# Moving four more pairs per quarter from the folded to the batch form in a pairwise bilinear kernel

**Trace summary.** One profiled execution on the slowest core, in us unless ns is written; L12 is line 12 of the kernel. 1 busy time (PEld: TensorE's weight loads), 2 busy tenths in 40 slices (PEclk: granted clock), 3 DMA queues, 4 the chain that ended last, 5 costly groups with the idle time before them and its releaser, 6 DMA issues.

```text
span 889.9 us, 15317 instructions
## 1 busy us (share of the span) xinstructions
PE 880.6 (99%) x4616; PEld 330.4 (37%) x4616; DVE 846.8 (95%) x753; ACT 472.0 (53%) x3202; POOL 812.5 (91%) x352
## 2 busy tenths in 40 slices
PE   9999999999999999999999999999999999999996
PEld 4333333333333333333333334333333333333332
DVE  7999999999999999999999999999999999999995
ACT  1256665665225665656613557565551365755664
POOL 5999999898899998989899999898989998999985
PEclk9999999999999999999999999999999999999999
DMA  9843544355864344526585535443666544443411
GB/s 353 320 160 135 188 143 141 112 197 175 304 212 161 127 170 140 168 93 203 191 304 191 166 129 175 145 140 127 207 221 249 192 154 155 164 142 130 133 61 37
DMA packets 68482, 153.84 MB, mean 173 GB/s; under 512 B 10672, under 2 KB 10928, under 8 KB 68400
## 3 DMA queue, kind: packets, MB, share of 16 engines
q1 hardware_dynamic: 51264, 127.16, 42.4%
q10 hardware_dynamic: 17136, 25.70, 8.0%
HBM read 127.66 MB, written 25.17 MB: 172 GB/s over the span
## 4 chain that ended last, share of the span: by engine, by line
PE 97%; ACT 1%; POOL 1%; issue 0%; DVE 0%; POOLq 0%; ACTq 0%; DVEq 0%
PE ps L257 68%; PE ps L291 19%; PE ps L268 10%; ACT bprod L416 1%; POOL low L388 1%; PE ps L301 0%; POOLq L153 0%; DVE high L343 0%; ACT o_blk L403 0%; ACTq L405 0%; DVE bprod L343 0%; DVE low L343 0%; DVE zeros L325 0%; DVEq L342 0%
## 5 line engine op out<-in xcount | busy, mean ns | idle before, releaser
L388 POOL TENSOR_TENSOR low<-low,high 128x1024 f32<-128x1024 f32 x312 | 730.4, 2373 | 68.2 <-DVE high L343 67.6
L257 PE MATMUL ps<-moving,wT 64*128 64x512 f32 x2736 | 633.3, 599 | 0.8
L343 DVE TENSOR_TENSOR low<-ps,mult 128x1024 f32<-128x1024 f32 x312 | 378.1, 1212 | 17.3 <-PE ps L257 16.3
L416 ACT ACTIVATE bprod<-bprod 128x64 f32<-128x64 f32 x1536 | 368.8, 242 | 45.8 <-ACT o_blk L403 30.8
L257 PEld LDWEIGHTS ps<-moving,wT 64*128 64x128 f32 x2736 | 253.8, 186 | 367.3 <-issue 232.1
L343 DVE TENSOR_TENSOR high<-ps,mult 128x1024 f32<-128x1024 f32 x312 | 378.0, 1212 | 10.6 <-PE ps L257 10.5
L416 ACT ACTIVATION_READ_ACCUMULATOR bprod<-bprod 128x1 f32 x1536 | 287.8, 187 | 0.1
L403 ACT ACTIVATE o_blk<-ps 128x512 f32<-128x512 f32 x93 | 55.5, 597 | 319.2 <-PE ps L291 319.2
L291 PE MATMUL ps<-low,pick 128*32 128x512 f32 x1488 | 179.7, 598 | 0.5 <-POOL low L388 0.5
L343 DVE TENSOR_TENSOR bprod<-ps,x_nat 128x1024 f32<-128x1024 f32 x96 | 116.4, 1212 | 4.9 <-PE ps L268 4.9
L268 PE MATMUL ps<-wB,moving 64*128 64x512 f32 x384 | 100.7, 601 | 0.0
(11 more groups left out here) (6 smaller groups left out, 0.6 us busy)
## 6 DMA issues: line engine op xcount, KB each, us to landing
wT<-w SPq DMA_DIRECT2D x139, 320.0 KB, 3.0
xo<-xd SPq DMA_DIRECT2D x60, 512.0 KB, 4.4
out<-o_blk ACTq DMA_DIRECT2D x93, 256.0 KB, 2.1
moving<-xv SPq DMA_DIRECT2D x79, 256.0 KB, 4.7
mult<-xm SPq DMA_DIRECT2D x35, 512.0 KB, 5.5
wB<-wb SPq DMA_DIRECT2D x24, 256.0 KB, 3.3
x_nat<-xn SPq DMA_DIRECT2D x16, 256.0 KB, 6.6
out_b<-b_out ACTq DMA_DIRECT2D x24, 32.0 KB, 2.1
```

The source lines that it names most:

```text
L257: mm = pe.matmul(ps_slot(v)[:, u, :], wT[rows, g % WSLOTS, n % GROUP * P:n % GROUP * P + P], moving_of(ch, pairs[u])[rows, :], start=True, ...
L343: dve.tensor_tensor(to, ps_slot(v), by, ALU.mult).then_inc(prod_ready, 1)
L388: pool.tensor_tensor(low_of(j), low_of(j), high[:, FOLDS[j] % HIGH, :, :], ALU.add).then_inc(fold_ready, 1)
L416: act.activation(products, products, ACT.Copy, accum_out=b_out[:, n % 2, b, e:e + 1]).then_inc(reduced, 1)
```

**Old kernel.**

- median of three runs (lowest, highest): 891.15 us (891.01, 891.94)
- profiled execution: time, span: 891.75 us, 889.9 us
- TensorE (PE) busy: 880.6 us, 99%
- VectorE (DVE) busy: 846.8 us, 95%
- GpSimd (POOL) busy: 812.5 us, 91%
- ScalarE (ACT) busy: 472.0 us, 53%
- DMA: 153.84 MB, mean 173 GB/s
- granted TensorE clock: 0.999 of full

**Task.**

```python
# r_inputs: (2048, 40, 64), param: (64, 780, 64), 780 = 40 * 39 / 2 pairs i < j
p = inputs[:, rowidx]      # x_i
q = inputs[:, colidx]      # x_j
out = jnp.einsum('bie,fie,bif->bi', p, param, q)   # x_i^T W_ij x_j for each batch row and pair
return out[:, None, :]
```

**Change tried.** Ten instead of six pairs per quarter meet quads 0 and 1 as batch tiles; six pairs (5, 8, 11, 14, 16, 18) of the sixteen from 4 on stay with fold tiles. Fold tiles go from 312 to 280 in all, batch tiles from 96 to 160, and the own slots done by ScalarE and GpSimd from 36 to 44. The order of tiles in a quarter is made anew: batch and own tiles stand at even distances by slots. ScalarE may do four instead of three reductions after a slot, and what is left of them at the end is done ahead of the last groups of sums. Some buffers have one more place (`moving`, `low`, `high`), `x_nat` one less, and the scratch for dynamic DMA is given as 4096.

```diff
--- before.py
+++ after.py
@@ -30,23 +30,24 @@
 RING = 4
 GROUP = 5
 WSLOTS = 6
-MOVING = 13
+MOVING = 14
 MULT = 10
-LOW = 12
-HIGH = 4
+LOW = 13
+HIGH = 5
 BPROD = 3
 WB = 2
-XN = 6
+XN = 5
 TILES = 4
 LAG = 10
 OWN = 4
 WARM = 4
 OUTS = 3
 SPILL = 2
-REDUCE = 3
+REDUCE = 4
 BEHIND = 5
 
-BATCH_PAIRS = list(range(8, N // 2, 2))
+FOLD_PAIRS = [5, 8, 11, 14, 16, 18]
+BATCH_PAIRS = [a for a in range(4, N // 2) if a not in FOLD_PAIRS]
 NB = CH // P
 
 
@@ -56,18 +57,23 @@
             if m > 1 or 2 * q + a not in BATCH_PAIRS]
     batch = [("batch", a, b) for a in BATCH_PAIRS for b in range(NB)]
     own = [("own", d, k) for d in range(NQ // 2) for k in range(3)]
-    out = []
-    for i, tile in enumerate(fold):
-        out.append(tile)
-        if batch and 4 * i >= 48 + 11 * (24 - len(batch)):
-            out.append(batch.pop(0))
-        if len(own) > 2 and 5 * i >= 20 + 24 * (15 - len(own)):
-            out.append(own.pop(0))
-    assert not batch
-    return out + own
+    end = own[-2:]
+    slots = 2 * len(fold) + len(batch) + len(own)
+    due = [(6 + (slots - 16) * i / len(batch), tile) for i, tile in enumerate(batch)]
+    due += [(10 + (slots - 20) * i / len(own[:-2]), tile) for i, tile in enumerate(own[:-2])]
+    due.sort(key=lambda d: d[0])
+    out, at = [], 0
+    while fold or due:
+        if due and (not fold or at >= due[0][0]):
+            out.append(due.pop(0)[1])
+        else:
+            out.append(fold.pop(0))
+        at += 2 if out[-1][0] == "fold" else 1
+    return out + end
 
 
 CHUNK = chunk_tiles()
+FIRST_FOLD = [min(t[1] for t in CHUNK if t[0] == "fold" and t[2] == m) for m in range(NQ - 1)]
 NT = len(CHUNK)
 ALL = [(ch, t) for ch in range(CHUNKS) for t in CHUNK]
 KIND = [t[0] for _, t in ALL]
@@ -80,7 +86,7 @@
 FOLDS = [KIND[:j].count("fold") for j in range(len(ALL) + 1)]
 BATCHES = [KIND[:j].count("batch") for j in range(len(ALL) + 1)]
 BATCH_TILES = [j for j in range(len(ALL)) if KIND[j] == "batch"]
-SPILLED = [j for j, (_, (kind, d, k)) in enumerate(ALL) if kind == "own" and (k == 0 or k == 1 and d < 4)]
+SPILLED = [j for j, (_, (kind, d, k)) in enumerate(ALL) if kind == "own" and (k == 0 or k == 1 and d < 4 or k == 2 and d < 2)]
 SPILLED_SLOTS = [FIRST_SLOT[j] for j in SPILLED]
 SPILLS = [sum(i < j for i in SPILLED) for j in range(len(ALL) + 1)]
 
@@ -422,8 +428,15 @@
             act.dma_start(moving[:, 0, :], xv[0, PAIRS[0]]).then_inc(moving_ready[0], 16)
             act.dma_start(mult[:, 0, 1, :], xm[0, 0, :, 1, :]).then_inc(mult_ready[0], 16)
             edge, done = 0, 0
-            for what, k in ORDER + [("end", FIRST_SLOT[-1] + BEHIND)] * (16 * BPROD):
+            for p, (what, k) in enumerate(ORDER):
                 if what == "sums":
+                    if p == SLOT_AT[-1] + 1:
+                        while edge < 16 * len(BATCH_TILES):
+                            reduce_edge(edge // 16, edge % 16)
+                            edge += 1
+                        while done < CHUNKS * len(BATCH_PAIRS):
+                            store_batch(done)
+                            done += 1
                     out_sums(k)
                 elif k in SPILLED_SLOTS:
                     spill_slot(SPILLED_SLOTS.index(k))
@@ -455,7 +468,7 @@
                 n = mult_no(ch, q)
                 if n >= MULT:
                     pch, old = divmod(n - MULT, NQ - 1)
-                    end = tile_no(pch, ("fold", 2 * NQ - 1, old))
+                    end = tile_no(pch, ("fold", FOLD_PAIRS[-1] if old < 2 else 2 * NQ - 1, old))
                     sp.wait_ge(prod_ready, BY_DVE[LAST_SLOT[end] + 1])
                 if n == 0:
                     sp.dma_start(mult[:, 0, 0, :], xm[ch, q, :, 0, :]).then_inc(mult_first, 16)
@@ -503,7 +516,7 @@
                     if (ch, pair) not in seen:
                         load_moving(ch, pair)
                     seen.add((ch, pair))
-                if kind == "fold" and a == 2 * b + 2 + (b < 2 and 2 * b + 2 in BATCH_PAIRS):
+                if kind == "fold" and a == FIRST_FOLD[b]:
                     load_mult(ch, b)
                 if kind == "batch" and b == 0:
                     load_wb(ch, a)
@@ -553,7 +566,7 @@
                         w_in[W_NO[j] + k, rows, size * r:size * r + size] = block[:, size * k:size * k + size]
     w_in = np.ascontiguousarray(w_in.reshape(NGH, GROUP, P, P).transpose(0, 2, 1, 3).reshape(NGH, P, GROUP * P))
 
-    nc = bacc.Bacc("TRN2", target_bir_lowering=False, num_devices=1)
+    nc = bacc.Bacc("TRN2", target_bir_lowering=False, num_devices=1, dynamic_dma_scratch_size=4096)
     xv_ap = nc.dram_tensor("xv", xv_in.shape, F32, kind="ExternalInput").ap()
     xm_ap = nc.dram_tensor("xm", xm_in.shape, F32, kind="ExternalInput").ap()
     xn_ap = nc.dram_tensor("xn", xn_in.shape, F32, kind="ExternalInput").ap()
```

**Estimate beforehand.** VectorE and TensorE were taken to bound the kernel almost together: 832 + 49 = 881 us by VectorE, 844 + 31 = 875 by TensorE. The middle, a little lower for the even mixture, gave 877 us, range 869 to 890.

**Effect.** Change in run time: -1.6%.

The changed kernel took 877.12 us (876.72 to 877.58), the kernel before 891.08 us (890.93 to 891.94) beside it: ratio 0.984, 95% interval 0.982 to 0.986. The profiled execution has a span of 875.1 us, 14.8 less than before. Of all executions that stand behind this document one, of the run with short groups and six pairs, took 2895.63 us at a granted clock of 0.275 of full; all others had 0.997 or more, and only those are compared.

A forecast was written before the change was run, and what follows sets the result against it.

The forecast's parts named there:

- 15 us off TensorE: 32 fewer summed fold tiles remove 8 groups of sums at 1.86 us each, taking TensorE from 859 to 844 us.
- 8 products less, 9 us off VectorE: VectorE loses 8 products to ScalarE and GpSimd at 1.13 us each, going from 841 to 832 us.
- keep the gaps as they were: Each engine's time outside its own work stays unchanged: 49 us added for VectorE, 31 us for TensorE.
- VectorE's gaps: Start, end and waits between products: about 49 us between 841 us of products and the 889.9 us span.
- TensorE's 31 us: The 859 us of TensorE's slots and groups lie 31 us below the span; this was added to 844.
- 881 and 875: Spans forecast after the change: 832 + 49 = 881 us by VectorE, 844 + 31 = 875 us by TensorE.
- a little: The even mixture of tiles puts the forecast a little below the middle of 881 and 875, at 877 us.
- The danger on ScalarE: Reductions go from 1536 to 2560, busy time to 720 us; sums copies queue behind them; slower overall given 0.11.
- 0.3 us at each copy: Delay of each of 129 ScalarE copies would cost 39 us, about 900 us or more, unless the ring hides most.

**Why the time came out where it did.**

The change took the kernel from 891.1 to 877.1 us, ratio 0.984 (0.982 to 0.986); the forecast was 877, between 869 and 890. The direction was right and the time within the range. The sum behind it was not right in all terms, and that 877 was hit so closely was luck in part.

**Main cause, shown.** The largest part comes from the four more pairs per quarter in batch form. They take 8 of 93 groups of sums away (a group is the matmuls that sum four tiles over the partitions), 1.86 us of TensorE each. With 44 own slots done by ScalarE and GpSimd ("spilled") in both, ten pairs took 877.1 us and six pairs 883.4 (6.3 us less); with 36 such slots 880.4 and 886.2 (5.8 less). The way it works is TensorE's time in the groups: when each group was cut to half its length (1.00 us instead of 1.86 from its start to the next slot's, by leaving out the sums of two of its four tiles), ten pairs took 851.8 us and six pairs 852.6. From VectorE's first product to its last the two then took the same, 839.3 and 839.2 us, where they had been 5.5 us apart (863.9 and 869.4).

**"15 us off TensorE" was the right size for the engine and too big for the time.** The prediction took 8 x 1.86 = 15 us as TensorE's bound falling. Only about 6 us reached the time. TensorE and VectorE pace the kernel by turns. From the start of one group of sums to the next, a stretch of ten slots with no spilled slot took 11.31 us, ten products at VectorE's 1.131. A stretch of nine slots with a spilled one took 10.06 us, above the 9.05 us of its eight products, and ended in a wait of VectorE of 0.92 us. The whole trace goes the same way: 23 stretches of nine slots with one spilled took 9.94 us in the mean, near TensorE's 9.78 (1.86 and nine times 0.88), while 25 of nine with none took 10.09, near VectorE's 10.18. Work that leaves TensorE pays in stretches of the kind that TensorE paces.

**"8 products less, 9 us off VectorE" failed in the same way.** The eight more spilled slots gave 3.3 us with ten pairs (880.4 to 877.1) and 2.8 us with six (886.2 to 883.4). A spilled slot takes a product of 1.13 us from VectorE and leaves its 0.88 us of matmuls on TensorE. So it makes more stretches in which TensorE is the later one: VectorE's waits behind its first product rose by 5.3 and 5.5 us with the eight spills.

**The step that failed was to keep the gaps as they were.** The prediction put VectorE's gaps (49 us between its products' time and the span) and TensorE's 31 us on top of each engine's own work, and took the middle of 881 and 875. The gaps are no constant. Between the first product and the last, VectorE's waits were 27.7 us before, 31.7 with 44 spilled slots and six pairs, 21.6 with 36 and ten pairs, and 26.9 with both parts. One part lengthens them and the other shortens them by about as much, which is why they look unchanged from before to after.

**Spans were taken for a time.** The 881 and 875 are spans, counted from the profile's 889.9 us, while the time of an execution is 1.8 us longer. The middle of the two, 878, stands for a time of about 880 us, and the measured span was 875.1. So the sum itself was some 3 us too high.

**A term was missing: the end.** The 49 us held 9.2 us behind the last product. Sixteen reductions of 0.24 us and a store stood behind the last copy of sums there, with nothing else at work. The diff does them ahead of the last groups. That edit alone took the kernel before from 891.8 to 887.9 us, 4.0 us, ratio 0.996 (0.995 to 0.997). It was in the diff and in the trace, and the prediction did not price it. Here is the luck: it expected some 12 us from fewer groups and fewer products together, which gave about 9, and the 4 us of the end, for which it had no term, filled the place.

**The even mixture was put down as "a little".** New order, buffers and four reductions a slot together, without more pairs or spills, took 886.2 us, where the early end alone took 887.9. That is 1.7 us; the intervals of their ratios (0.9926 to 0.9954 and 0.9947 to 0.9972) overlap, so it is not secured, though the time between the first and the last product also fell, from 873.9 to 872.1 us. The parts of it were not told apart.

**The danger on ScalarE was sized well and did no harm that shows.** Its busy time was forecast at 720 us and was 712.7. In 37 of 85 cases the group of sums was done, or nearly, when it came to copy it. With half of its reductions left out it was early each time, and the kernel took 876.9 us against 877.1. So the delay cost 1 us at most, and not the forecast 0.3 us at each copy, 39 us in all. That the ring of four PSUM positions covered it is the likely reason; no run changed the ring.

The parts, in the order in which they were put on, in us: 891.8 before; 887.9 with the early end (-4.0); 886.2 with the mixture, buffers and reductions per slot (-1.7); 880.4 with the ten pairs (-5.8); 877.1 with the eight spills (-3.3). Each difference is one of medians whose ratios are known to about 0.15%, 1.3 us, and the last time was measured beside a kernel before of 891.1 us, not 891.8. From the first product to the last the same steps gave 0, 1.9, 5.4 and 2.8 us, in one profile of each.

**What to carry to other kernels.**

When two engines are within a few per cent of each other and only a few buffers lie between them, neither bound holds for the whole: lay out each stretch between two long pieces of work and take the larger of both engines' times there. Work that leaves one engine is worth only the stretches where that engine is the later; here 15 us less on TensorE gave 6, and 9 us less on VectorE gave 3. This names the engine that paces, but its size is rough. Added up over the order of tiles of these kernels, with 1.86 us for a group, 0.88 for a slot and 1.131 for a product, the larger times give as an estimate 9 to 11 us for the pairs and 2 to 4 for the spills, where 5.8 to 6.3 and 2.8 to 3.3 were measured. One reason is in the trace: eight stretches of ten slots with one spilled took 10.89 us in the mean, more than TensorE's 10.66 and VectorE's 10.18.

Look also behind the last main instruction of the trace: off-path work left there was paid in full here, and moving it ahead by a few lines was worth 4 us. And add up in one measure: a sum that starts from the profile's span gives a span, not a time.

**What the runs showed of the hardware.**

Leaving out eight of the sixteen matmul instructions of a group of sums did not shorten it (1.91 us against 1.92), since those left out went to two of four blocks of 32 output partitions that are worked on at the same time. Leaving out the second pass over the same four blocks did (1.06 us). So a count of instructions that leaves aside where their output lies did not give TensorE's time here. The Trainium skill, "TensorE: Matmul & The Clock Gate", section "Part 3: Packing small matmuls — row/col tiling", describes this concurrency, and these numbers agree with it.
